# A decoder layer with 16 experts: order of the products, high and low parts in the expert loop, and the router's exponential

### Which function is being tuned?

```python
x = x + self_attention(layernorm(x))          # 2 x 256 tokens, width 256
x = x + cross_attention(layernorm(x), ctx)    # 512 context rows for each batch
h = layernorm(x)                              # 512 tokens
logits = h @ router_weight.T + router_bias    # 16 experts
top_val, top_idx = jax.lax.top_k(logits, 4)
top_val = jax.nn.softmax(top_val, axis=-1)
router_scores = jnp.zeros_like(logits).at[rows, top_idx].set(top_val)
gate_up = jnp.einsum('th,ehd->etd', h, gate_up_proj) + gate_up_proj_bias[:, None, :]
gate, up = jnp.minimum(gate_up[..., ::2], 7.0), jnp.clip(gate_up[..., 1::2], -7.0, 7.0)
glu = gate * jax.nn.sigmoid(gate * 1.702)
out = jnp.einsum('etd,edh->eth', (up + 1.0) * glu, down_proj) + down_proj_bias[:, None, :]
x = x + (out * router_scores.T[:, :, None]).sum(axis=0)
```

### What does the change do?

In an expert VectorE does both products, then both low parts, then all four weighted sums; before it was product 0, low 0, product 1, two sums, low 1, two sums. ScalarE makes both high parts of the hidden activations before it rounds the gate/up weights of expert e + 2. ScalarE's exponential in the router is replaced by a tanh: with t = tanh(d / 8), exp(d) is ((1 + t) / (1 - t)) to the fourth power, whose quotient and powers VectorE computes. The table set of Gelu is requested before the last tokens' high parts.

```diff
@@ ScalarE
             context_take(3)
+            a.preload_act_table_set("gelu_apprx_sigmoid_and_others")
             act.wait_ge(xs_done, NC)
...
-            a.activation(elog[:, :, :], dlog[:, :, :], ACT.Exp).then_inc(elog_done, 1)
+            a.activation(elog[:, :, :], dlog[:, :, :], ACT.Tanh, scale=0.125).then_inc(elog_done, 1)
...
                 take(0)
                 take(1)
                 high(0)
+                high(1)
                 if not isinstance(e, int) or e + 2 < E:
                     high_gate_up(e + 2, slot, pair + 1)
-                high(1)
                 if not isinstance(e, int) or e + 1 < LAST:
                     high_down(e + 1, 1 - slot, pair + slot)
@@ VectorE
             link(i)
+            dve.wait_ge(elog_done, 1)
+            v_.tensor_scalar(root[:, :, :], elog[:, :, :], -1.0, 1.0, ALU.mult, ALU.add)
             link(v_.tensor_tensor(within[:, :, :], rank[:, :, :], need[:, :].unsqueeze(2).to_broadcast([P, NC, E]), ALU.is_le))
+            v_.reciprocal(esel[:, :, :], root[:, :, :])
             link(v_.tensor_tensor(sel_eq[:, :, :], eq[:, :, :], within[:, :, :], ALU.mult))
+            v_.scalar_tensor_tensor(out=root[:, :, :], in0=elog[:, :, :], scalar=1.0, in1=esel[:, :, :], op0=ALU.add, op1=ALU.mult)
             link(v_.tensor_tensor(sel[:, :, :], sel_eq[:, :, :], gt[:, :, :], ALU.add))
-            dve.wait_ge(elog_done, 1)
+            link(v_.tensor_tensor(esel[:, :, :], root[:, :, :], root[:, :, :], ALU.mult))
+            link(v_.tensor_tensor(elog[:, :, :], esel[:, :, :], esel[:, :, :], ALU.mult))
             link(v_.tensor_tensor(esel[:, :, :], elog[:, :, :], sel[:, :, :], ALU.mult))
...
                 product(0)
+                product(1)
+                low(0)
                 if isinstance(e, int) and e == 0:
                     dve.wait_ge(scoreT_ps, 1)
                     v_.tensor_copy(scoreT[:, :], PS[0:E, 5, :]).then_inc(scoreT_done, 1)
-                low(0)
-                product(1)
-                if isinstance(e, int) and e == 0:
                     low(1)
...
                 else:
-                    weighted_sum(e - 1, 1 - slot, (0, 1))
                     low(1)
-                    weighted_sum(e - 1, 1 - slot, (2, 3))
+                    weighted_sum(e - 1, 1 - slot, range(NC))
```

More of the change, by code:

```diff
@@ L133, in decoder_layer @@
         elog = sb("elog", [P, NC, E])
+        root = sb("root", [P, NC, E])
         esel = sb("esel", [P, NC, E])
```

### Where does the old version spend its time?

One profiled execution on the slowest core, in us unless ns is written; L12 is line 12 of the kernel. 1 busy time (PEld: TensorE's weight loads), 2 busy tenths in 40 slices (PEclk: granted clock), 3 DMA queues, 4 the chain that ended last, 5 costly groups with the idle time before them and its releaser, 6 DMA issues. The chain is left out here.

```text
span 225.8 us, 4387 instructions
## 1 busy us (share of the span) xinstructions
PE 215.7 (96%) x1394; PEld 175.9 (78%) x1394; DVE 176.1 (78%) x433; ACT 125.6 (56%) x248; POOL 84.3 (37%) x70
## 2 busy tenths in 40 slices
PE   7999999998997998899999999999999999999995
PEld 2688767776685987698797888888888887887894
DVE  3579887777768546888979879879879889889865
ACT  2239789778533219266466476385384484484540
POOL 6359989001011010443444435435426426425000
PEclk9999999999999999999999999999999999999999
DMA  6894420000000000040340340430421422310002
GB/s 181 328 378 140 141 86 0 0 4 0 3 0 0 3 0 1 0 142 20 122 129 12 139 126 17 139 101 38 139 77 62 139 64 75 139 46 0 0 0 93
DMA packets 7997, 17.41 MB, mean 77 GB/s; under 512 B 928, under 2 KB 3120, under 8 KB 7856
## 3 DMA queue, kind: packets, MB, share of 16 engines
q1 hardware_dynamic: 7552, 16.94, 22.9%
q10 hardware_dynamic: 432, 0.31, 0.4%
HBM read 16.72 MB, written 0.52 MB: 76 GB/s over the span
## 5 line engine op out<-in xcount | busy, mean ns | idle before, releaser
L307 POOL TENSOR_TENSOR WLg<-raw_g,WHg 128x1024 fp32r<-128x1024 f32 x16 | 38.3, 2394 | 49.8 <-ACT WHg L407 49.6
L837 DVE SCALAR_TENSOR_TENSOR pt<-pt 128x512 f32<-128x512 f32 x30 | 49.4, 1648 | 4.2 <-DVE pt L833 1.8
L536 ACT ACTIVATE HH<-pt 128x512 fp32r<-128x512 f32 x30 | 19.0, 632 | 53.1 <-DVE pt L837 53.0
L1155 PE MATMUL PS<-XH,WHg 128*128 128x512 f32 x120 | 47.0, 392 | 0.7 <-ACT pt L527 0.7
L1155 PE MATMUL PS<-XL,WHg 128*128 128x512 f32 x120 | 46.9, 391 | 0.0
L1155 PE MATMUL PS<-XH,WLg 128*128 128x512 f32 x120 | 46.7, 389 | 0.0
L1171 PE MATMUL PS<-WHd,HH 128*128 128x256 f32 x120 | 35.3, 294 | 1.5 <-DVE HL L842 1.1
L1171 PE MATMUL PS<-WLd,HH 128*128 128x256 f32 x120 | 33.9, 283 | 0.0
L1171 PE MATMUL PS<-WHd,HL 128*128 128x256 f32 x120 | 33.9, 283 | 0.0
L842 DVE TENSOR_TENSOR HL<-pt,HH 128x512 fp32r<-128x512 f32 x30 | 22.2, 739 | 11.0 <-ACT HH L536 11.0
L314 POOL TENSOR_TENSOR WLd<-raw_w,WHd 128x512 fp32r<-128x512 f32 x15 | 19.7, 1315 | 28.4 <-ACT WHd L413 28.3
(11 more groups left out here) (157 smaller groups left out, 349.2 us busy)
## 6 DMA issues: line engine op xcount, KB each, us to landing
raw_g<-we_d SPq DMA_DIRECT2D x16, 512.0 KB, 4.0
raw_w<-we_d SPq DMA_DIRECT2D x16, 256.0 KB, 2.7
ctxT<-ctxT_d SPq DMA_DIRECT2D x1, 1024.0 KB, 10.0
ctx_sb<-ctx_d SPq DMA_DIRECT2D x1, 1024.0 KB, 12.1
wqkv<-wqkv_d SPq DMA_DIRECT2D x3, 256.0 KB, 5.0
out_d<-x SPq DMA_DIRECT2D x4, 128.0 KB, 1.8
rows<-rows_d SPq DMA_DIRECT2D x1, 264.0 KB, 6.3
x<-x_d ACTq DMA_DIRECT2D x2, 128.0 KB, 3.2
```

The costliest lines, as they stand in the source:

```text
L307: g.tensor_tensor(WLg[slot][:, :, :, :].rearrange("p k g f -> p (k g f)"), raw_g[slot][:, :], WHg[slot][:, :, :, :].rearrange("p k g f -> ...
L536: a.activation(HH[slot][:, m, :], hid[:, m, :], ACT.Copy).then_inc(hh_done, 1)
L837: v_.scalar_tensor_tensor(out=hid[:, m, :], in0=glu[:, m, :], scalar=GLU_MAX, in1=upc[:, m, :], op0=ALU.min, op1=ALU.mult).then_inc(hid_do ...
L1155: i = t.matmul(PS[:, 2 * m + part, :], w[slot][:, k, part, m * P:(m + 1) * P], xx[:, k, :], start=(n == 0), stop=(n == 3 * KD - 1))
```

### How fast was the old version?

| what | value |
| --- | --- |
| time, median of 3 (lowest, highest) | 227.85 us (227.73, 227.97) |
| the profiled execution: time, span | 227.91 us, 225.8 us |
| TensorE busy | 215.7 us, 96% of the span, granted clock 1.0 throughout |
| VectorE busy | 176.1 us, 78% |
| ScalarE busy | 125.6 us, 56% |
| GpSimd busy | 84.3 us, 37% |
| second line of the products (L837), x30 | 49.4 us, mean 1648 ns |
| GpSimd's low part of gate/up weights (L307), x16 | 38.3 us, mean 2394 ns |
| in the chain that ended last: gate/up (L1155), down (L1171), issue | 27%, 17%, 1% of the span |

### What happened to the run time?

Faster: a run takes 2.6% less time than it did.

The changed kernel takes 222.02 us (221.95 to 222.20, 4 runs) against 227.91 us (227.73 to 228.24, 4 runs) for the kernel before: ratio 0.9741, 95% interval 0.9724 to 0.9758. The span of the profiled execution went from 225.8 to 219.8 us.

The account below looks back on a forecast made before the run. TensorE was taken as the limit between first and last expert, but slowed by the loop of ScalarE and VectorE. 227.85 less 4.2 (loop) and 1.6 (start) gave 222.05, so 222.1 us, range 221.2 to 223.8.

Parts of the forecast that it names:

- the loop of two engines: In the experts, ScalarE and VectorE's mutual waiting was said to cost TensorE the missing 0.29 us per expert.
- The small wait ahead of its second matmul: In each expert's down, a small wait before the second matmul, counted within its 3.13 us against 2.87 free.
- The loop's term, 4.2 us: From the down of expert 0 to that of expert 14: 120.98 us falls to 116.8, saving 4.2 us.
- The loop at 6.2 us: Per expert, ScalarE and VectorE's loop after the change was estimated at 6.2 us, below TensorE's 8.34.
- The start's term, 1.6 us net: Before the first down: waits of 0.69 and most of 0.81 us go, less router costs; net 1.6 us saved.
- the score copy: In the router, copying the scores might cost 0.2 us despite the mostly hidden extra VectorE work.
- The router's extra 1.0 us on VectorE: Five small VectorE operations lengthen the router by about 1.0 us, mostly hidden, as scores come some 0.5 us early.
- The subtraction then meets weighted sums: In the experts, GpSimd's 2.40 us subtraction would fall on weighted sums, which read PSUM and showed no stretch.
- The way to slower: Later subtractions also catch the next expert's first product: loop about 10.8 us, total some 252 us; slower given 0.03.
- The sum: Whole kernel: 227.85 - 4.2 - 1.6 = 222.05, so 222.1 us.

### Why was the prediction right, and the terms that were off?

The main cause of the measured outcome: GpSimd's subtraction, which makes the low part of the next gate/up weights, held up VectorE's second product in each of experts 1 to 13, some 2.90 us instead of 0.69 (in expert 0 it held up the first low part, 2.24 us). That product stood in a loop of ScalarE and VectorE that took 8.63 us per expert, longer than TensorE's own 8.34. With the subtraction cut from 1024 to 128 columns and no order changed, the kernel went from 227.87 to 222.99 us, and TensorE's time from the down of expert 0 to that of expert 14 from 120.82 to 116.86 us, the changed kernel's 116.87. With VectorE's new order alone it took 223.44 us, with the same 116.86 us.

The traces show which instructions are held up. The second product (two inputs in SBUF) started 0.05 us behind the subtraction and ended 0.55 us behind its end. The clamp (one input) went from 0.43 to 1.33 us. The weighted sums (one input in PSUM) took 468 to 479 ns each, with the subtraction over them or not. The Trainium skill, "SBUF — State Buffer", section "Who interferes with whom", states that VectorE and GpSimd share one pair of SBUF ports as an exclusive lock: an instruction of VectorE with two inputs in SBUF contends with a GpSimd instruction that reads SBUF, a copy or tensor_scalar can contend with GpSimd in a two-port mode, whoever issues first has the pair for the whole instruction while the other blocks, and an instruction of VectorE with at most one SBUF input outside these modes does not contend. The three rows agree with it, the clamp's if it runs in a two-port mode, which the trace does not name.

Point by point:

- That the loop of two engines was the limit, and not TensorE's switch from gate/up to down: right. With the collision gone every down behind the first takes 2.87 us instead of 3.13, and ScalarE waits for TensorE.
- "The small wait ahead of its second matmul", which was to explain the down's 3.13 us: misread. TensorE waited ahead of the down's first matmul, for the second low part. That matmul starts 0.18 us sooner behind the gate/up than it did, the second another 0.11 sooner, together the 0.29 us per expert.
- The loop's term, 4.2 us: it measured 3.95. The step mixed two views: 216.84 for the down of expert 14 is the chain's start, 95.86 for that of expert 0 the matmul's. Both from the timeline give 120.82 instead of 120.98 us, and the stretch after was 116.87, not 116.8.
- The loop at 6.2 us: no row measures it, as TensorE now sets the pace. In its first turns, with the next expert's clamp and first product held up, GpSimd's subtractions started 7.30 us apart (99.80 to 107.10), short waits for TensorE included. That is more than 6.2, and still less than 8.34.
- The start's term, 1.6 us net: the down of expert 0 came 2.02 us earlier, 0.20 of it variation ahead of the router, so 1.82. The parts named do not make 1.6: waits of 0.69 and 0.81 us give 1.50 at most, less 0.2 for the score copy 1.3. Each wait was worth more than its idle time, because the matmul behind it also overlapped less with its neighbours: the gate/up of expert 1 came 0.84 us earlier, the down another 0.98.
- What frees the start: with both orders but without the router part, the kernel took 223.13 us, so the router part (tanh in place of the exponential, table load ahead) brings about 1.1 us; in the traces it is 0.94 of the 1.82 us. Either order alone brings the other 0.9 (0.91 us with ScalarE's, 0.89 with VectorE's). The prediction put the two gains down side by side and did not say that the router part's gain depends on the orders: with the router part alone the kernel took 228.05 against 227.92 us, no gain.
- The router's extra 1.0 us on VectorE: the scores came 0.97 us later in the span (88.10 against 87.13), 1.17 us from the same point of the router (84.09 and 84.29). They ended at 88.33, and TensorE began to turn them at 88.66: hidden, by 0.33 us and not 0.5. The score copy cost TensorE nothing: from the first matmul behind the turning to the first bias product it needed 2.90 us (89.02 to 91.92), and 2.91 before (90.16 to 93.07).
- "The subtraction then meets weighted sums": right. What was not said is that the next subtraction, of the down weights, meets the next expert's first clamp (1.33 us). Here it is free, because TensorE is the limit.
- The way to slower, a collision that moves to the next expert's first product: it is real, at a smaller price than the 10.8 us per expert named. With ScalarE's new order alone it came about, with 1.56 us of holding-up per expert and 8.69 us from one subtraction to the next, and that kernel took 227.71 us: the whole gain of the second product was given back. The changed kernel shows it too, for experts 2 and 3 (first products of 1.48 and 1.50 us); with VectorE's new order the loop has room for it.
- The sum: 222.1 us predicted, 222.02 measured. The loop's term was too large by 0.25 us, the start's too small by 0.22, and the two nearly cancelled. That the total came within 0.1 us is in part luck.

So of the three things that the change did in the experts and the router, VectorE's order carries the loop's 3.95 us, either order frees the first down, the router part adds 1.1 us because of it, and ScalarE's order adds nothing measurable beside VectorE's. Moving the sums last without moving the products cost 3.66 us (231.53 us).

### What carries over to other kernels?

When two engines hand work to each other in a ring, as ScalarE and VectorE do in the loop here, add up the ring before trusting the share of the busiest engine: here TensorE was busy 96% of the time and still went at the ring's pace, and the row that gave it away was a down of 3.13 us beside a free one of 2.87 in the chain that ended last. Look for one instruction whose mean is far above its shortest (1648 against 691 ns), find what runs over it on the engine that it collides with, and ask whether it stands in the ring; a stretched instruction outside the ring is free. Change an order only with the whole ring in view: of three pieces of one good change, VectorE's order alone was worth all of the loop's gain, ScalarE's alone nothing, and the late sums alone cost 1.6%.

### What did the runs show of the hardware that was not expected?

TensorE's clock fell in a short wait ahead of the first down. In the kernel with the tanh and the early table load but both old orders, the columns of this table by stretches are, from the left, the stretch, its length, busy time and count of each engine (PE, PEld, DVE, ACT, POOL), the granted clock, DMA share and GB/s:

```profile
92.00:94.00 2.00, 2.00 (x10) 1.40 (x8) 2.00 (x1) 0.00 (x0) 1.94 (x1) 1.00 0.00 0
94.00:96.00 2.00, 0.40 (x3) 0.07 (x1) 1.30 (x3) 1.48 (x3) 0.25 (x1) 0.86 0.00 0
96.00:98.00 2.00, 2.00 (x9) 2.00 (x10) 1.91 (x6) 1.98 (x4) 1.04 (x1) 0.50 0.00 0
```

Behind 1.60 us without work TensorE ran at half clock, 1.2 instead of 2.4 GHz: its matmuls started 0.21 us apart instead of 0.12, and the down of expert 0 took 4.40 us where it took 3.07 in the changed kernel. Yet the stretch to the down of expert 14 was 120.83 us against 120.82 in the kernel before's profile, where the clock stayed at 1.0. The chain that ended last shows how TensorE made the loss good:

```profile
95.93 4.40 PE PS L1178 x24
...
105.80 2.87 PE PS L1178 x24
...
139.26 3.13 PE PS L1178 x24
```

Its next downs took 2.87 us, 8.34 apart, until it had caught up with the loop of ScalarE and VectorE; then they took 3.13 again. Where the mean clock was lower still, the time was longer: the three runs of this kernel with 0.985 took 228.7 to 228.9 us, the other nine (0.991 to 1.0) 227.7 to 228.3.

The low clock went with the wait. Of the 27 runs of the five kernels that have no wait ahead of the first down none had a mean clock below 0.999. Of the 46 runs with a clock on record of the three that have one (0.81, 0.85 and 1.60 us in their profiles) 27 had 0.985 to 0.993. No run varied the length of the wait by itself, so that it causes the fall is not shown. In the kernel before, with its 0.81 us, these were 7 of 13 runs and 9 of 17, and no cost is clear: their medians are 228.25 us against 227.83 for the other six, and 227.92 against 228.00 for the other eight.

GpSimd is held up too, when VectorE comes first: its subtraction for the down weights took 1.29 us alone and 1.74 us where VectorE's low part, begun before it, was still under way (158.78 in the kernel with VectorE's order alone).

A reciprocal of 64 columns on VectorE took 0.55 us, where the other operations of the router on 64 columns took 0.16 to 0.23.
